# A recommendation tower on one core: Gram products placed between layer matmuls, transposes between look-ups, ids queued earlier, selections made in larger pieces

**Profiler page.** How to read it: one execution, slowest core, us unless ns; L and a number is a source line. 1 busy time by engine, 2 the same in 40 slices (tenths; PEclk the granted TensorE clock), 3 DMA queues, 4 the chain that set the end, 5 groups by cost and what they waited for, 6 DMA issues and landing times.

```text
span 419.7 us, 14189 instructions
## 1 busy us (share of the span) xinstructions
PE 351.5 (84%) x6416; PEld 325.1 (77%) x6416; DVE 234.3 (56%) x463; ACT 114.8 (27%) x188; POOL 275.8 (66%) x264
## 2 busy tenths in 40 slices
PE   0761487898899998998899889997899889998857
PEld 0761485798779887997889887996889887998656
DVE  5780573994339821992369533980379533952221
ACT  2352034223322303313231332221232332221302
POOL 6887797777777777777777777777777777000000
PEclk9986599999999999999999999998999999999979
DMA  6999532243123422344224422433224322000000
GB/s 190 267 270 234 141 70 68 50 128 100 53 60 100 104 75 59 82 104 98 53 53 125 114 53 58 109 93 78 59 56 126 104 52 61 27 0 3 3 2 0
DMA packets 18149, 36.53 MB, mean 87 GB/s; under 512 B 5462, under 2 KB 7134, under 8 KB 18090
## 3 DMA queue, kind: packets, MB, share of 16 engines
q1 hardware_dynamic: 9882, 18.83, 17.0%
q0 software_dynamic: 8192, 16.79, 15.7%
q10 hardware_dynamic: 16, 0.01, 0.0%
HBM read 35.60 MB, written 0.01 MB: 85 GB/s over the span
## 4 chain that ended last, share of the span: by engine, by line
PE 73%; ACT 11%; SPq 7%; issue 4%; DMA 3%; DVE 1%; ACTq 0%
PE vec_ps L344 19%; PE vec_ps L346 19%; PE gram_ps L374 13%; ACT vecs L540 8%; PE h_ps L389 7%; PE h_ps L390 6%; PE h_ps L391 6%; DMA ids<-ids_matrix 3%; SPq L295 2%; SPq L278 2%; PE h_ps L433 2%; PE vec_ps L383 2%; SPq L297 2%; ACT vecs L523 2%; ACT h_hi L549 1%
## 5 line engine op out<-in xcount | busy, mean ns | idle before, releaser
L323 POOL DMA_INDIRECT rows<-tbl,index x256 | 274.9, 1074 | 79.2 <-issue 76.5
L344 PE MATMUL vec_ps<-select,table_hi 125*128 125x256 f32 x704 | 173.8, 288 | 31.8 <-DVE select L644 19.2
L346 PE MATMUL vec_ps<-select,table_lo 125*128 125x256 f32 x704 | 171.8, 286 | 1.0 <-issue 1.0
L644 DVE TENSOR_SCALAR select<-ids,row_nof 125x512 fp32r<-125x512 int32 x352 | 153.4, 498 | 22.0 <-DMA ids<-ids_matrix 18.5
L344 PEld LDWEIGHTS vec_ps<-select,table_hi 125*128 125x128 f32 x704 | 137.4, 195 | 36.1 <-issue 36.1
L346 PEld LDWEIGHTS vec_ps<-select,table_lo 125*128 125x128 f32 x704 | 137.5, 195 | 0.0
L374 PE MATMUL gram_ps<-vecs 128*27 128x27 f32 x4096 | 54.3, 193 | 22.6 <-ACT vecs L540 14.2
L374 PEld LDWEIGHTS gram_ps<-vecs 128*27 128x27 f32 x4096 | 44.5, 104 | 34.4 <-ACT vecs L540 18.0
L523 ACT COPY vecs<-vec_ps 128x512 f32<-128x512 f32 x40 | 32.6, 816 | 139.5 <-PE vec_ps L346 139.5
L662 DVE SCALAR_TENSOR_TENSOR h_lo<-h_ps,h_hi 128x512 fp32r<-128x512 f32 x16 | 11.1, 692 | 76.4 <-ACT h_hi L549 65.3
L695 DVE STREAM_TRANSPOSE gram_b<-gram_ps 128x864 f32<-128x864 f32 x16 | 17.3, 1082 | 53.7 <-PE gram_ps L374 53.7
(11 more groups left out here) (47 smaller groups left out, 246.2 us busy)
## 6 DMA issues: line engine op xcount, KB each, us to landing
ids<-ids_matrix SPq DMA_DIRECT2D x40, 240.0 KB
rows<-tbl,index POOLq DMA_INDIRECT x256
table_raw<-tbl SPq DMA_DIRECT2D x6, 480.0 KB
table_raw<-tbl SPq DMA_DIRECT2D x4, 600.0 KB
dense_t<-dense_by_dim SPq DMA_DIRECT2D x8, 128.0 KB, 3.3
w1p<-w_pairs SPq DMA_DIRECT2D x1, 672.0 KB
ids<-ids_matrix SPq DMA_DIRECT2D x40, 10.0 KB
w2s<-w SPq DMA_DIRECT2D x1, 512.0 KB
```

Of the source, the lines that this page charges most:

```text
L323: nc.gpsimd.indirect_dma_start(out=rows[r][:, v * D:(v + 1) * D], out_offset=None, in_=gather_tables[v][:, :], in_offset=bass.IndirectOffs ...
L344: nc.tensor.matmul(half, table_hi[m][:, c, :], chosen, start=c == 0 and i == 0, stop=False, skip_group_check=True)
L346: last = nc.tensor.matmul(half, table_lo[m][:, c, :], chosen, start=False, stop=c == STEPS[group] - 1, skip_group_check=True)
L644: nc.vector.tensor_scalar(select[:, step % SELECT_RING, :, :], ids[n % IDS_RING][:, :, :], numbers[:, c:c + 1], None, ALU.is_equal).then_i ...
```

**Timings so far.**

| | before |
|---|---|
| median of three runs | 423.57 us (423.24 to 426.19) |
| the profiled execution: its own time, its span | 422.28 us, 419.7 us |
| TensorE busy (matmuls) | 351.5 us, 84% |
| TensorE weight loads, overlapping | 325.1 us, 77% |
| VectorE busy | 234.3 us, 56% |
| GpSimd busy | 275.8 us, 66% |
| ScalarE busy | 114.8 us, 27% |
| the chain that ended last | PE 73%, ACT 11%, SP's queue 7%, issue 4%, DMA 3%, DVE 1% |
| granted TensorE clock, mean | 0.963 of full speed |

**Task.**

```python
e = jnp.stack([tbl_0[ids[:, 0]], ..., tbl_25[ids[:, 25]]], axis=1)
all_vecs = jnp.concatenate([dense_proj[:, None, :], e], axis=1)      # (2048, 27, 128)
interactions = jnp.einsum('bnd,bmd->bnm', all_vecs, all_vecs)
interact_flat = interactions[:, rows, cols]                          # upper triangle, 351
z = jnp.concatenate([dense_proj, interact_flat], axis=1)
h = jnp.concatenate([z, dense_proj], axis=1)
h = jnp.maximum(h @ W_top1 + b_top1, 0.0)                            # 607 -> 512
h = jnp.maximum(h @ W_top2 + b_top2, 0.0)                            # 512 -> 256
y = h @ W_top3                                                       # 256 -> 1
```

**Change tried.**

- In TensorE's program, a group of four transposes stands after each look-up, where all groups of a tile stood together after the last. Gram matmuls are cut into pieces of two or four positions (eight or sixteen products) and placed between the matmuls of layer 1 and layer 2. The first look-up of the next turn stands ahead of layer 2.
- `h1_ps` has two column blocks instead of four; the freed PSUM bank holds the row numbers (`row_ps`).
- A selection instruction covers one table and half of its steps (4 or 5 steps of 256 rows) instead of both tables and one step, as `tensor_tensor` with the row numbers read from PSUM; `select` holds three such pieces instead of eight steps.
- The ids of the fourth and fifth pair of the first turn are queued between tables, ahead of the weights. ScalarE and VectorE follow TensorE's new order.

```diff
-    SELECT_RING = 8
+    SELECT_RING = 3
...
-        select = sb("select", [KV, SELECT_RING, 2, UB], fp32r)
+        select = sb("select", [KV, SELECT_RING, max(CV) // 2, UB], fp32r)
...
-        h1_ps = pb("h1_ps", [P, C1, UB])
+        h1_ps = pb("h1_ps", [P, 2, UB])
+        row_ps = pb("row_ps", [P, 512])
...
             ids_to_ring(0, 2)
+            table_to_low(4)
+            table_to_low(5)
+            ids_to_ring(0, 3)
+            table_to_low(6)
+            table_to_low(7)
             dense_to_ring(0)
-            for m in range(4, NMT):
+            ids_to_ring(0, 4)
+            for m in range(8, NMT):
                 table_to_low(m)
...
             dense_to_ring(1)
-            for g in range(IDS_RING, MG):
-                ids_to_ring(0, g)
...
+            def gram(turn, u, first, end):
...
+            def layer1_pairs(turn, bank, meanwhile=None):
...
                     for c in range(NC):
+                        last = products(h1_ps[:, o % 2, :], w1p_hi[:, c, rows_o], w1p_lo[:, c, rows_o],
+                                        pairs_hi[:, c, :], pairs_lo[:, c, :], False, c == NC - 1)
+                        if o % 2 == 1 and c == NC - 1:
+                            last.then_inc(h1_made, 1)
+                        if meanwhile:
+                            t, u, first = meanwhile
+                            at = first + 2 * (o % 2 * NC + c)
+                            gram(t, u, at, at + 2)
...
             def look_ups(turn):
-                for group in range(MG):
-                    look_up(turn, group)
-                    if group == 1 and turn > 0:
-                        tile_pairs(turn, ("XB", 1), turn * U - 1)
+                look_up(turn, 1)
+                if turn > 0:
+                    tile_pairs(turn, -1)
+                for k in T_FIRST:
+                    transpose_group(turn, k)
+                    if 2 + k < MG:
+                        look_up(turn, 2 + k)
...
+            for turn in range(1, TURNS):
                 look_ups(turn)
-                tile_vectors(turn, 0)
-                tile_gram(turn, 0, 0)
                 layer1_dense(turn - 1, 0)
-                layer1_pairs(turn - 1, 0)
-                tile_gram(turn, 0, 1)
+                layer1_pairs(turn - 1, 0, (turn, 0, 0))
+                if turn < TURNS - 1:
+                    transpose_group(turn, NG)
+                    transpose_group(turn, NG + 1)
+                gram(turn, 0, 12, 20)
+                if turn < TURNS - 1:
+                    for k in T_SECOND[2:]:
+                        transpose_group(turn, k)
                 layer1_dense(turn - 1, 1)
-                layer1_pairs(turn - 1, 1)
-                tile_vectors(turn, 1)
-                tile_gram(turn, 1, 0)
-                layer2(turn - 1)
-                tile_gram(turn, 1, 1)
-                tile_pairs(turn, ("X", 0), turn * U)
+                layer1_pairs(turn - 1, 1, (turn, 0, 20))
+                if turn < TURNS - 1:
+                    look_up(turn + 1, 0)
+                    layer2(turn - 1, (turn, 1))
+                else:
+                    layer2(turn - 1)
+                tile_pairs(turn, 0)
                 layer3(turn - 1)
...
+            def make_selection(turn, group, first=0, end=4):
...
-                for c in range(STEPS[group]):
-                    step = step_of(turn, group, c)
-                    if step % AT_ONCE == 0 and step >= SELECT_RING:
-                        dve.wait_ge(select_used, step + AT_ONCE - SELECT_RING)
-                    nc.vector.tensor_scalar(select[:, step % SELECT_RING, :, :], ids[n % IDS_RING][:, :, :],
-                                            numbers[:, c:c + 1], None, ALU.is_equal).then_inc(selected, 1)
...
+                half = STEPS[group] // 2
+                for i, part in ((0, 0), (0, 1), (1, 0), (1, 1))[first:end]:
+                    k = made_by(turn, group, i, part)
+                    if k >= SELECT_RING:
+                        dve.wait_ge(select_used, k + 1 - SELECT_RING)
+                    numbers = numbers_of(KINDS.index(STEPS[group]), part * half, half).broadcast_to([KV, half, UB])
+                    nc.vector.tensor_tensor(select[:, k % SELECT_RING, 0:half, :],
+                                            ids[n % IDS_RING][:, i:i + 1, :].broadcast_to([KV, half, UB]),
+                                            numbers, ALU.is_equal).then_inc(selected, 1)
```

More of the change, by code:

```diff
@@ L78, in dlrm_tower @@
     assert NMT % 2 == 0 and all(CV[2 * g] == CV[2 * g + 1] for g in range(MG))
-    assert all(n % AT_ONCE == 0 for n in STEPS) and STEPS[0] <= SELECT_RING
+    assert all(n % 2 == 0 for n in STEPS)
     groups = [list(range(g * G4, min(NGT, (g + 1) * G4))) for g in range(NG)]
@@ L192, in dlrm_tower, with bank_of @@
         T_PER_TURN = U * NG
[L193 to L203, removed]
+        T_FIRST = range(NG)
+        T_SECOND = range(NG, T_PER_TURN)
+        USERS = [("M", 0, 0)]
+        for turn in range(TURNS):
+            USERS += [("M", turn, 1)] + [("X", turn, -1)] * (turn > 0)
+            for k in T_FIRST:
+                USERS += [("T", turn, k)] + [("M", turn, 2 + k)] * (2 + k < MG)
+            if turn < TURNS - 1:
+                USERS += [("T", turn, k) for k in T_SECOND] + [("M", turn + 1, 0), ("X", turn, 0)]
+            else:
+                USERS += [("X", turn, 0)] + [("T", turn, k) for k in T_SECOND] + [("X", turn, 1)]
+        assert MG - 2 <= NG
+        def bank_of(kind, turn, n):
+            return vec_ps[USERS.index((kind, turn, n)) % 3]
         def dve_keeps(turn, k):
@@ L217, in wait_kept, with wait_bank @@
                 pe.wait_ge(kept_dve, kept_count(True, turn, k))
-        def wait_emptied(pe, turn, user):
-            kind, n = user
+        def wait_bank(pe, kind, turn, n):
+            before = USERS.index((kind, turn, n)) - 3
+            if before < 0:
+                return
+            kind, turn, n = USERS[before]
             if kind == "M":
@@ L227, in wait_emptied, with numbers_of, made_by @@
             else:
[L228 to L245, removed]
+                pe.wait_ge(pairs_high, turn * U + n + 1)
+                pe.wait_ge(pairs_low, turn * U + n + 1)
+        def numbers_of(kind, first, n):
+            at = sum(KINDS[:kind]) + first
+            return row_ps[0:KV, at:at + n].rearrange("p (n o) -> p n o", o=1)
+        def made_by(turn, group, i, part):
+            return ((turn * MG + group) * 2 + i) * 2 + part
         block = ctx.enter_context(nc.Block())
@@ L287, in _ @@
             ids_to_ring(0, 2)
+            table_to_low(4)
[3 more added lines that the diff above has]
+            table_to_low(7)
             dense_to_ring(0)
-            for m in range(4, NMT):
+            ids_to_ring(0, 4)
+            for m in range(8, NMT):
                 table_to_low(m)
+            for g in range(5, MG):
+                ids_to_ring(0, g)
             sp.dma_start(w1d[:, :], w1_dense[:, :]).then_inc(weights_in, 16)
@@ L330, in look_up @@
             def look_up(turn, group):
-                wait_bank(pe, turn, ("M", group))
+                wait_bank(pe, "M", turn, group)
                 if turn == 0:
@@ L334, in look_up @@
                     pe.wait_ge(lo_ready, 2 * group + 2)
-                out = vec_ps[bank_of(turn, ("M", group))]
-                for c in range(STEPS[group]):
-                    step = step_of(turn, group, c)
[L338 to L343, removed]
+                out = bank_of("M", turn, group)
+                for i in range(2):
+                    m = 2 * group + i
+                    half = out[:, i * UB:(i + 1) * UB]
+                    for c in range(STEPS[group]):
+                        part, at = divmod(c, STEPS[group] // 2)
+                        n = made_by(turn, group, i, part)
+                        if at == 0:
+                            pe.wait_ge(selected, n + 1)
+                        chosen = select[:, n % SELECT_RING, at, :]
                         nc.tensor.matmul(half, table_hi[m][:, c, :], chosen, start=c == 0 and i == 0, stop=False,
@@ L347, in look_up, with transpose_group @@
                                                 stop=c == STEPS[group] - 1, skip_group_check=True)
[L348 to L352, removed]
+                        if at == STEPS[group] // 2 - 1:
+                            last.then_inc(select_used, 1)
+            def transpose_group(turn, k):
+                tile, g = turn * U + k // NG, k % NG
                 r = tile % RING
[L354 to L365, removed]
+                pe.wait_ge(gathered[r][g], (tile // RING + 1) * (16 * len(groups[g])))
+                wait_bank(pe, "T", turn, k)
+                for i, v in enumerate(groups[g]):
+                    last = nc.tensor.transpose(bank_of("T", turn, k)[:, i * P:(i + 1) * P],
+                                               rows[r][:, v * D:(v + 1) * D], ident[:, :])
+                last.then_inc(vec_made, 1)
```

(188 more changed lines are left out.)

54 lines of the change are left out of this document (19 added, 35 removed).

**After the run.** Slower: a run takes 3.2% more time than it did.

The changed kernel took 439.31 us (median of four runs, 437.88 to 440.88), the kernel before 424.88 us in the same runs: 1.0325 times as long, 95% interval 1.0273 to 1.0378. It is slower by 3.3%. The profiled execution took 440.88 us and spans 439.0 us, 19.3 us more than before. In the later runs of the experiments the median of the kernel before was 426.80 us (19 runs); every ratio here is taken from the fast runs alone and so differs a little from the quotient of the medians.

The account below looks back on a forecast made before the run. TensorE was taken to set every turn but the first, which VectorE would then set. Sum: 423.6 - 9 - 2 - 12.5 + 10.5 + 1.3 = 411.9 us; the gaps might give a little more, so 411 us, range 397 to 421.

Parts of the forecast that it names:

- The start: First turn: the ids' wait gone, less longer selections, gains 9 us, and about 2 us more from the transposes.
- the 13.72 us wait for the ids: First turn: TensorE idles as VectorE lacks the fourth pair's ids; queued early, they come before VectorE asks, saving 13.7 us.
- 2 us of gain: First turn: the first four groups of transposes no longer follow the look-ups in a row, about 2 us.
- the later turns: Kind changes and held look-ups on TensorE, net of the gaps: +1.5 us a turn for seven turns, 10.5 us.
- about forty changes between Gram products and layer matmuls: TensorE, each turn: twenty pieces change the kind of matmul about forty times, 0.1 us each or up to 4 us.
- gaps inside long Gram runs: TensorE, later turns: cutting the runs gives back issue gaps, estimated at half of the up to 4 us a turn.
- look-ups held by VectorE: Later turns: VectorE, 4.7 us slower a turn with three selections ahead, may hold look-ups for a microsecond.
- The transposes between look-ups: Later turns: transposes before each Gram matrix no longer wait, 0.89 us each, some 12.5 us over 14 waits.
- VectorE's selections: VectorE, each turn: 44 old selections at 498 ns, 21.9 us; new ones 26.6 us, 4.7 more.
- The way to the other side: VectorE: selections cost nearly twice a subtraction, look-ups held some 5 us a turn, about 435 us; slower by over 1%: 0.09.
- The last layers: Last turn: one layer-1 bank pair instead of two, so the second half waits for evictions, +1.3 us.

**Why the prediction was wrong.**

The prediction said 411 us, faster by 3%; the change was slower by 3.3%. The main cause of the measured outcome is the Gram products cut into pieces between the layer matmuls: with them put back in whole runs and all else of the change kept, the kernel took 424.51 us, 0.9945 times before, instead of 1.0325. At each of 20 places a turn the change to Gram products and back cost about 0.20 us. The second cause is ScalarE's copy of the dense vectors in the first turn, placed ahead of work that was ready: with that copy alone moved back behind the look-ups the kernel took 431.41 us, 1.0098 times before. With both undone it took 417.68 us, 0.9804 times before. The pieces account for most of the time lost; the start accounts for most of the miss, 17.5 of some 28 us, as a gain was forecast there.

- **The start, forecast 11 us shorter, came out 6.5 us longer: the largest miss.** This is counted to the start of the first layer 3, the last step of a turn's work, less one look-up (3.84 us) that the new order does in advance. The prediction took the 13.72 us wait for the ids out of the first turn, put 4.7 us of longer selections against it and added 2 us of gain: "the start gains 13.7 - 4.7 = 9 us, and about 2 us". That step failed. It took one wait out of the chain and didn't ask what each engine's program would stand for next.
  - ScalarE's copy was a term put at nothing. The new queue order put the dense load behind four tables and behind a wait of the queue itself (it was issued at 19.02 us and landed at 34.96), and ScalarE's new program has `keep_dense(0)` ahead of the fifth table. ScalarE stood 15.65 us, and VectorE 10.5 us behind it. With that copy moved back the first layer 3 came 6.7 us earlier. Both orders stand in the changed program.
  - The wait itself was really there, and was taken at its full length. With the new order of loads alone on the kernel before, 414.16 us or 0.9742 times before, the first layer 3 came 8.3 us earlier: VectorE then waited 5.2 us for later tables.
  - The first pieces already stand in this stretch: with the Gram products whole the first layer 3 came 2.0 us earlier.
- **In the later turns the costs were seen, and their net was taken at half.** The prediction had up to 4 us a turn for about forty changes between Gram products and layer matmuls, half of that back for gaps inside long Gram runs, and a microsecond for look-ups held by VectorE. These parts come to 3 us; the sum used +1.5 for seven turns, and no reason stands for the difference. That is the second step that failed. In the mean of the five middle turns layers 1 and 2 lost 3.0 us (12.51 against 9.52), about 0.20 us at each place, the Gram products gave back 1.1 (6.88 against 7.98) and the look-ups cost 1.3 (22.16 against 20.90): 3.2 us. With whole runs in the new kernel the five turns were 2.3 us shorter each, and the span 18.2 us.
- **The transposes between look-ups did what was forecast.** Transposes with their waits fell from 6.20 to 4.08 us a turn, 2.1 us; the prediction had 1.8. No run has them alone.
- **VectorE's selections were sized too low.** The prediction counted 498 ns for each of the old selections (the 0/1 comparisons), 4.7 us less a turn than the new ones. Eight old ones in a row took 3.29 us, 0.41 each: the durations of neighbours overlap. By the length of whole rows the new selections cost 1.32 us more for each of three pairs of tables and 1.63 for each of two, 7.2 us a turn. The way to the other side that the prediction named, selections at nearly twice the price of a subtraction, didn't come: they took 1216 ns at 1024 elements and 1481 at 1280, as the subtractions do (1224 and 1484). The Trainium skill ("VectorE: DVE Perf Modes", the section on the TRN2 errata) gives (N+151)/0.96 ns for an fp32 `tensor_tensor` add, measured there at 512 and 2048 elements; worked out for 1024 and 1280 that is an estimate of 1224 and 1491 ns, and the trace agrees.
- **The last layers** were forecast 1.3 us longer and were 2.95 us longer (27.42 against 24.47 us from the seventh layer 3 to the eighth). With two blocks of `h1_ps` the second half of layer 1 has to wait for the first to be emptied, 1.56 us for VectorE by the trace, as the prediction said. The granted clock in this stretch was 0.81 against 0.86 before; in the run with whole Gram products, whose last layers have the same program, it was 0.87 and the stretch took 26.09 us. The two were not tried apart.

**What to carry to other kernels.**

When a queue is reordered, list for each engine the first thing that its program stands for and when that now arrives: a wait that is moved out of one queue comes back where a program in fixed order asks for something loaded late. Filling gaps on TensorE with small products pays only if the changes of kind are counted: here 0.20 us at each place, whether the piece had 16 or 32 records, against gaps of 1.1 to 1.4 us a turn. And a rise in TensorE's busy time with the same matmuls was a loss here, not a gain: read from start to start.

**What the runs showed of the hardware.**

- Changing between full-width layer matmuls and Gram products cost about 0.20 us there and back, beyond the work of both, and the same at 16 records a piece (0.55 us for three layer matmuls instead of 0.35) as at 32 in layer 2 (0.55 again). A record is one entry of the profile; a Gram product has two. The Gram products write 27 partitions at four offsets of 32. Four full-width transposes between such matmuls, fp32 in the kernel like the Gram products, cost nothing of the kind: with the first matmul behind them they took 0.55 us (201.36 to 201.91), as much as four transposes at 0.11 us and one matmul at 0.12. So the change of number format alone doesn't explain the price; that the narrow form does is not shown, since transposes are another operation. The Trainium skill ("TensorEngine Tiling (Array Packing)", Tiling Modes) says that a change of tiling mode drains TensorE; the rows agree with that as far as they go, but no row tells whether the mode changes here.
- Long runs of Gram products have gaps in which TensorE waits for nothing that the profile shows. In the run with whole runs, 256 records took 4.30 to 5.65 us in five turns, 17 to 22 ns each; the longest has one gap of 1.94 us in it. In pieces of 32 they took 0.35 us, 11 ns each. The pieces did remove these gaps; the changes cost more.

```profile
214.83 3.33 PE L382 MATMUL gram_ps<-vecs 128*27 128x27 f32 x222
220.10 0.46 PE L382 MATMUL gram_ps<-vecs 128*27 128x27 f32 x34 [1.94 <-issue]
```
